# A graph attention layer and three graph convolutions on one core: pass A in the even steps of pass B, 176 units of it in pairs beside the convolution

**Profiler page.** The page is one execution under the profiler, slowest core; times in us unless marked ns, Lnnn a source line. Parts: engine busy times, 40 slices in busy tenths (PEclk is TensorE's granted clock), DMA queues, the critical chain, the costliest instruction groups (busy, mean ns, idle before and its releaser), DMA issues.

```text
span 7183.6 us, 97180 instructions
## 1 busy us (share of the span) xinstructions
PE 6581.9 (92%) x35760; PEld 2489.2 (35%) x35760; DVE 5990.0 (83%) x8789; ACT 2778.4 (39%) x5206; POOL 1950.4 (27%) x1879
## 2 busy tenths in 40 slices
PE   5999998999989999899999999999999999999999
PEld 1333333333333333333333333333333333333334
DVE  5999788887889878898789887889878998789981
ACT  0444404553045530555205552155511555125560
POOL 1333213332133321333113331133312333123320
PEclk9999999999999999999999999999999999999999
DMA  4433423334233342333323333333333333333310
GB/s 105 113 111 107 97 76 102 97 94 97 76 103 100 96 95 74 105 100 99 89 82 100 99 101 85 85 98 100 104 79 90 98 100 106 76 92 99 95 54 5
DMA packets 278007, 661.76 MB, mean 92 GB/s; under 512 B 90330, under 2 KB 129946, under 8 KB 277018
## 3 DMA queue, kind: packets, MB, share of 16 engines
q1 hardware_dynamic: 277530, 655.55, 34.0%
HBM read 630.81 MB, written 24.58 MB: 91 GB/s over the span
## 4 chain that ended last, share of the span: by engine, by line
PE 65%; DVE 22%; ACT 9%; issue 3%; DMA 1%; SPq 0%; ACTq 0%; POOL 0%; DVEq 0%; POOLq 0%
PE pB L653 17%; PE pO L545 12%; PE pB L521 11%; DVE pB L738 9%; PE pA L480 8%; ACT E L974 8%; DVE pA L698 7%; PE pB L533 7%; PE pB L480 4%; PE pB L657 1%; PE pO L578 1%; PE pA L533 1%; PE pA L521 1%; PE misc L462 1%; PE misc L489 1%
## 5 line engine op out<-in xcount | busy, mean ns | idle before, releaser
L974 ACT ACTIVATE E<-pB 125x500 f32<-125x500 f32 x4260 | 2266.0, 585 | 2057.4 <-PE pB L533 2057.2
L738 DVE SCALAR_TENSOR_TENSOR pB<-pB,MT 125x1000 f32<-125x1000 f32 x2130 | 2582.6, 1214 | 435.7 <-PE pB L521 431.8
L698 DVE CUSTOM_DVE_ANT_0 pA<-pA,M 125x1000 f32<-125x1000 f32 x1749 | 2101.3, 1201 | 201.7 <-PE pA L480 193.9
L521 PE MATMUL pB<-FS,FO 96*125 96x500 bf16 x4260 | 1546.1, 410 | 298.6 <-ACT E L974 211.3
L653 PE MATMUL pB<-AT,M3S 125*64 125x500 fp8e4 x10368 | 1332.4, 381 | 38.0 <-DVE M3S L889 37.9
L533 PE MATMUL pB<-FQ,FO 98*125 98x500 bf16 x4260 | 1285.4, 383 | 51.6 <-DVE pB L738 48.1
L1103 POOL TENSOR_SCALAR M<-A 125x1000 bf16<-125x1000 f32 x576 | 592.6, 1029 | 2620.4 <-DVE cm L698 1641.7
L545 PE MATMUL pO<-E,VA 125*17 125x500 f32 x9216 | 1202.8, 594 | 4.0 <-ACT E L974 4.0
L480 PE MATMUL pA<-FO,FS 96*125 96x500 bf16 x3498 | 1097.4, 395 | 85.6 <-DVE cm L698 81.7
L1113 POOL TENSOR_SCALAR MT<-AT 125x1000 bf16<-125x1000 f32 x576 | 592.5, 1029 | 2144.2 <-issue 2052.2
L521 PEld LDWEIGHTS pB<-FS,FO 96*125 96x125 bf16 x4260 | 511.9, 135 | 1702.3 <-ACT E L974 1612.0
(11 more groups left out here) (84 smaller groups left out, 2322.3 us busy)
## 6 DMA issues: line engine op xcount, KB each, us to landing
A<-in_adj SPq DMA_DIRECT2D x576, 437.5 KB
AT<-in_adj_turned SPq DMA_DIRECT2D x576, 437.5 KB
A<-in_adj SPq DMA_DIRECT2D x576, 50.8 KB
AT<-in_adj_turned SPq DMA_DIRECT2D x576, 50.8 KB
scratch<-M3S SPq DMA_DIRECT2D x48, 375.0 KB, 4.2
FS<-scratch SPq DMA_DIRECT2D x288, 62.5 KB, 3.0
FO<-scratch SPq DMA_DIRECT2D x48, 375.0 KB, 12.7
E<-in_x_turned SPq DMA_DIRECT2D x8, 750.0 KB, 23.5
```

What stands on the lines that cost most here:

```text
L521: last = mm(bank_b(b, s)[0:P, a, 0:C], FO[0:KS, h, P * (i % T):P * (i % T) + P], FS[0:KS, h, C * (s // UNITS):C * (s // UNITS) + C], start ...
L698: v.tensor_tensor_reduce(pu, pu, banks(M16[:, p % 3, :]), 1.0, NEG, ALU.add, ALU.max, cm[:, p // NJ % 2, h, p % NJ:p % NJ + 1]).then_inc(m ...
L738: v.scalar_tensor_tensor(out=pu, in0=pu, scalar=0.0, op0=ALU.max, in1=MT[:, e % RING, s // PAIRS % 2, :].unsqueeze(1).broadcast_to([P, 2, C]),
L974: nc.scalar.activation(E[0:P, s % 4, C * a:C * a + C], bank_b(b, s)[0:P, a, 0:C], ACT.Exp, scale=0.2).then_inc(exp_done, 1)
```

**Starting point.**

| | before |
|---|---|
| median of three runs | 7183.4 us (7175.86 to 7188.35) |
| the profiled execution: its own time, its span | 7185.41 us, 7183.6 us |
| mean granted TensorE clock | 0.988 |
| TensorE (PE) busy | 6581.9 us, 92% |
| VectorE (DVE) busy | 5990.0 us, 83% |
| ScalarE (ACT) busy | 2778.4 us, 39% |
| GpSimd (POOL) busy | 1950.4 us, 27% |
| chain that ended last | PE 65%, DVE 22%, ACT 9% |

**Computes.**

```python
f_self  = einsum('bnf,hfd->hbnd', x, attention_kernel)
f_other = einsum('bnf,hfd->hbdn', x, attention_kernel_2)
scores  = einsum('hbnd,hbdm->hbnm', f_self, f_other)
masked  = adj * scores
masked  = where(masked >= 0, masked, 0.2 * masked) / sqrt(16)
attn    = softmax(masked where adj, else -1e9) * (adj != 0)
x = layernorm(x + relu(attn @ feats + bias))
H = relu(conv(x, 0)); H = relu(conv(H, 1)); H = conv(H, 2)
#   conv(X, l) = adj @ (X Wm_l^T) + X Ws_l^T + b_l
x = layernorm(x + H)
```

**Change tried.** In samples 1 to 7, pass A in pass B runs one unit in each even step, instead of five units in eight steps; values run in odd steps as before. 176 units instead of 150 stand in the convolution of the sample before, two at a time every seven slots from slot 36, instead of one every four slots from slot 48. Bank pairs and waits are unchanged, and so is the first sample's own pass A.

```diff
--- before.py
+++ after.py
@@ -67,12 +67,13 @@
 
 ALL = NC * UNITS
 TILE_UNITS = NJ * H
-AHEAD = 150
+AHEAD = 176
 FIRST = 60
 SLOTS = 3 * T
 GROUP = T // GROUPS
 HALF = T // 2
-A_FROM = LAYERS * GROUPS * SLOTS - 4 * AHEAD
+A_FROM = 36
+A_EVERY = 7
 LAST_A = ALL + 5
 DRAIN = ALL + 11
 QK_FROM = 232
@@ -86,8 +87,8 @@
     if b == 0:
         n = FIRST + s
         return n if n <= LAST_A else None
-    n = AHEAD + 5 * s // 8
-    return n if n <= LAST_A and 5 * (s + 1) // 8 > 5 * s // 8 else None
+    n = AHEAD + s // 2
+    return n if n <= LAST_A and s % 2 == 0 else None
 
 
 def alone_from(b):
@@ -273,12 +274,11 @@
             return scr_out[n % 2], 16 * (n // 2 + 1)
 
         N_CONST = 5
-        A_EVERY = 4
-
-        def unit_g(at):
+
+        def units_g(at):
 
             n, r = divmod(at - A_FROM, A_EVERY)
-            return n if r == 0 and 0 <= n < AHEAD else None
+            return (2 * n, 2 * n + 1) if r == 0 and 0 <= n < AHEAD // 2 else ()
 
         def apart(eng):
 
@@ -611,9 +611,9 @@
                         turn_back(b, j - 1)
                 if j == 0 and l >= 1 and s == 10:
                     messages(b, l, GROUPS - 1)
-                n = unit_g(at)
-                if b + 1 < B and n is not None:
-                    step_a(b + 1, n)
+                if b + 1 < B:
+                    for n in units_g(at):
+                        step_a(b + 1, n)
 
             def turn_nodes(b, j):
 
@@ -899,10 +899,10 @@
                     split_messages(b, l + 1, j - 1)
                 if j == 0 and l >= 1 and s == 10:
                     split_messages(b, l, GROUPS - 1)
-                n = unit_g((l * GROUPS + j) * SLOTS + s)
-                if b + 1 < B and n is not None:
-                    before_relu(b + 1, n)
-                    after_relu(b + 1, n)
+                if b + 1 < B:
+                    for n in units_g((l * GROUPS + j) * SLOTS + s):
+                        before_relu(b + 1, n)
+                        after_relu(b + 1, n)
                 if l == LAYERS - 1 and j >= 1 and s % 6 == 0 and s >= 12:
                     i = s // 6 - 2
                     if i <= 6:
```

**Predicted.** No engine full: pass B steps end on the matmul, exponential and free-bank round or TensorE's own longer work. Seven samples, each -43 us in pass B and +10 us in the convolution, give -231 us: about 6950 us, between 6870 and 7030.

**Outcome.** The kernel now needs 3.7% less time.

The kernel takes 6915.5 us after the change (median of four runs, 6911.89 to 6920.65) against 7184.42 us before (four runs). The ratio is 0.9628, 95% interval 0.9611 to 0.9644: faster by 3.7%.

What follows compares the result with a forecast made beforehand.

Steps and rivals of the forecast that it cites:

- The pace of pass B: Pass B's mixed steps: alternating steps take 3.81 us a pair, 1.905 us a step against 2.114, 46 us a sample over 222 steps.
- What sets that pace: Pass B: TensorE's second matmul pair, ScalarE's exponential and free bank end a step, or TensorE's own work when longer.
- 43 us a sample from pass B: Pass B: 46 us for each sample from the alternating steps, less 3 us for shift steps that no longer hide.
- the 3 us: Pass B: taken off the 46 us a sample for shift steps that no longer hide.
- 10 us a sample for the convolution: Convolution: 10 us added a sample, some waits coming in as VectorE needs about 2.4 us of each pair of units.
- a bound of 15 us: Convolution: 88 pairs at most 2.82 us, 248 us against 229 us for 150 units; fewer bare slots leave +15 us at most.
- the saved switch and the waits: Convolution: a pair takes less than 2.82 us since it switches once; some waits come in with two buffers and message splits.
- The sum: Whole kernel: seven samples change, 7 x (-43 + 10) = -231 us, so about 6950 us.
- The strongest way to slower: VectorE slips behind, pass B steps stay 2.11 us, 26 more units lengthen each convolution 31 us: 7400 us; chance of slower 0.04.

**Why the prediction was right.**

The main cause of the 269 us: in pass B, TensorE does pass A's matmuls in the even steps in time that it otherwise waits for ScalarE's exponential. With the same number of units in pass B, but in the odd steps, where the values matmuls already fill that wait, the kernel took 7262.3 us instead of 6915.5 us; and TensorE's idle time before pass B's first matmul that an exponential ended was 415 us there, 211 us before the change and 13 us after it.

- **The pace of pass B, forecast as steps of 1.85 us (a unit, no values) and 1.96 us (values, no unit) in turn, 3.81 us a pair instead of 4.23 us.** It held to the hundredth: eight steps take 15.25 us instead of 16.91 us. The two kinds of step already stood in the trace of before, and the change leaves no others. Not all of the 1.66 us is the filled wait: 0.40 us was one step in eight in which TensorE reached a unit while the maximum of the unit in the step before still held the bank pair. The forecast counted that step among the long ones and didn't tell it apart.
- **What sets that pace, forecast as the round of matmul, exponential and free bank in one step and TensorE's own work in the other, not VectorE.** With the unit's columns cut from 500 to 20 on TensorE and on VectorE, a pair of steps still took 3.81 us, with VectorE busy for 5.16 us of 7.62 us. The trap was that VectorE with its 13.89 us of 15.25 us looks like the limit; it fits, and it isn't.
- **43 us a sample from pass B.** It was 50 us: 48.6 us in the mixed steps, those beside pass A, and 3.0 us in the lone ones behind them, of which there are two fewer, less 1.5 us between the convolution and the first exponential. The mis-sized term is the 3 us that were taken off for steps in which VectorE also turns maxima into a shift, and which were expected to show in the new pace. What the mixed part takes above its regular pace fell instead, from 14.4 us (485.8 - 223 x 2.114) to 8.6 us (437.2 - 225 x 1.905). The lone steps were not counted. The 1.5 us are a moved boundary more than added time: with the old pace put back in pass B and the same convolution, the first exponential again comes 3.8 us behind it, and the convolution is 1.2 us longer.
- **10 us a sample for the convolution, from a bound of 15 us.** It was 11.6 us. The bound took 2.82 us for a pair of units with seven slots, close to 2.84 us, which a pair takes whose second unit waits for its banks; one that doesn't wait takes 2.59 us. The forecast named the saved switch and the waits and priced neither, so that they left about 10 us was in part luck. With single units the convolution took 305.1 us instead of 296.6 us, so pairing saves 8.5 us of what 26 more units cost.
- **The sum named one source and there were two.** The forecast wrote the gain as a pace over the same steps and didn't ask what the 26 units alone do. With the old pace of five units in eight steps put back and the 176 units in the convolution kept, the kernel took 7075.3 us: about 105 us of the gain then come from the move and 160 us from the new pace, place and rate together. These shares depend on the order: with the 112 units that are left all in the odd steps, pass B took 592.3 us against 592.8 us before, where about three of five of its 138 units stood there. The move is also what makes the even steps enough, since by the code the last sixth of pass B starts at step 240 and needs all shifts, and 138 units at every second step would last to step 274.

The Trainium skill's page "Perfetto Trace Analysis" says, under "Identifying the Most-Contended Engine", that matmul busy time is a poor measure of how near TensorE is to its limit, and under "Optimization Strategy" that one should look for the gaps on the engine and for what blocks it there. The traces agree: the same 35760 matmuls count 6581.9 us of busy time before and 6466.1 us after, 92% and 94% of the span, and the repeated gap of 0.52 us that an exponential ended was where the unit went.

The strongest way to slower, that VectorE slips behind and pass B keeps its old pace, did not come about.

**What to carry to other kernels.**

Where a loop's steps differ, write down for each kind of step what ends it, a round through other engines or the engine's own work, and put filler work into the kind that ends on the round: there it costs next to nothing, and in the other kind it costs its full time. Such lengths can be read before any change where the old schedule already mixes all kinds. When filler is moved to another stage, group it if the engine pays for each switch, and look for the wait that the grouping brings.

**What the runs showed of the hardware.**

- The 0.14 us read of VectorE's maximum costs next to no time of its own where the next operation is ready: on the timeline of after it starts at 1203.62 us, in the same instant as the rectifier behind it and 1.12 us after the maximum, as the maximum starts 1.12 us after the rectifier before it without a read. That rectifier lasts 1.24 us instead of 1.21 us. The page counts 326.3 us of such reads as busy.

```profile
1201.38 1.21 DVE L738 SCALAR_TENSOR_TENSOR pB<-pB,MT 125x1000 f32<-125x1000 f32 x1 [0.61 <-PE pB L521]
1202.50 1.20 DVE L698 CUSTOM_DVE_ANT_0 pA<-pA,M 125x1000 f32<-125x1000 f32 x1
1203.62 0.14 DVE L698 DVE_READ_ACCUMULATOR2_ANT cm<- 125x1 f32 x1
1203.62 1.24 DVE L738 SCALAR_TENSOR_TENSOR pB<-pB,MT 125x1000 f32<-125x1000 f32 x1
```

- A switch of TensorE between the fp8 matmuls of the slots and the bf16 ones of a unit costs 0.26 us for the way there and back. It counts as busy time and not as idle time: the convolution's 10368 matmuls have 1250.1 us of busy time with units in pairs and 1362.8 us with the same units one at a time. What in the switch costs the time, the types or the shapes, no run tells apart.
